# New orders of the VectorE, ScalarE and GpSimd work within a group, and of all engines in the last two groups, in a graph attention kernel

**Profile.** One profiled execution on the slowest core, in us unless ns is written; L12 is line 12 of the kernel. 1 busy time (PEld: TensorE's weight loads), 2 busy tenths in 40 slices (PEclk: granted clock), 3 DMA queues, 4 the chain that ended last, 5 costly groups with the idle time before them and its releaser, 6 DMA issues.

```text
span 520.9 us, 9453 instructions
## 1 busy us (share of the span) xinstructions
PE 507.2 (97%) x3183; PEld 395.5 (76%) x3183; DVE 391.7 (75%) x910; ACT 350.9 (67%) x791; POOL 123.5 (24%) x116
## 2 busy tenths in 40 slices
PE   8999999999999999999999999999999999999993
PEld 7978887777868687777868777786868777786771
DVE  4843467788878777887877777887877888887874
ACT  4645264857667684867758585766768486779763
POOL 0033111230402132230312223040212223022113
PEclk9999999999999999999999999999999999999998
DMA  8790405053270817235090725427071623501334
GB/s 295 135 219 6 77 0 82 1 103 141 34 209 0 197 45 159 83 62 180 7 232 2 161 81 89 153 33 209 0 178 63 143 99 60 183 21 42 142 121 161
DMA packets 152247, 54.81 MB, mean 105 GB/s; under 512 B 133796, under 2 KB 133796, under 8 KB 152228
## 3 DMA queue, kind: packets, MB, share of 16 engines
q1 hardware_dynamic: 152064, 54.54, 40.3%
q10 hardware_dynamic: 164, 0.03, 0.0%
HBM read 37.78 MB, written 16.78 MB: 105 GB/s over the span
## 4 chain that ended last, share of the span: by engine, by line
PE 73%; DVE 20%; issue 4%; ACT 2%; DVEq 0%; ACTq 0%
PE ring L1069 44%; PE p_bank L1112 11%; PE o_bank L1138 6%; PE ring L1091 5%; DVE att L785 4%; DVE k_sb L799 3%; PE ring L1004 3%; DVE y L733 3%; DVE row_scale L792 2%; DVE xt_raw L707 2%; DVE att L795 2%; DVE deg L786 2%; ACT k_turned L516 2%; PE p_bank L978 1%; PE o_bank L978 1%
## 5 line engine op out<-in xcount | busy, mean ns | idle before, releaser
L378 POOL TENSOR_TENSOR xt_lo<-xt_raw,xt_hi 128x512 fp32r<-128x512 f32 x64 | 84.8, 1329 | 118.8 <-ACT xt_hi L473 118.8
L483 ACT COPY y<-ring 64x512 f32<-64x512 f32 x160 | 92.8, 580 | 20.2 <-PE ring L1069 17.4
L1069 PE MATMUL ring<-wvo_hi,xt_lo 128*128 128x512 f32 x256 | 101.0, 394 | 3.1 <-ACT k_turned L516 3.1
L1069 PE MATMUL ring<-xt_hi,tri_hi 128*128 128x512 f32 x256 | 101.5, 396 | 0.0
L1069 PE MATMUL ring<-wvo_hi,xt_hi 128*128 128x512 f32 x256 | 100.2, 391 | 0.0
L1069 PE MATMUL ring<-xt_lo,tri_hi 128*128 128x512 f32 x256 | 99.7, 390 | 0.0
L1069 PE MATMUL ring<-xt_hi,tri_lo 128*128 128x512 f32 x256 | 99.7, 390 | 0.0
L1069 PE MATMUL ring<-wvo_lo,xt_hi 128*128 128x512 f32 x256 | 99.6, 389 | 0.0
L733 DVE COPY y<-ring 64x512 f32<-64x512 f32 x96 | 65.7, 684 | 20.8 <-PE ring L1069 19.7
L810 DVE SCALAR_TENSOR_TENSOR x_res<-o_bank,x_res 128x512 f32<-128x512 f32 x58 | 40.0, 689 | 35.4 <-PE o_bank L1138 35.0
L1112 PEld LDWEIGHTS p_bank<-y,xt_raw 128*64 128x64 f32 x1024 | 55.6, 137 | 11.8 <-issue 11.8
(11 more groups left out here) (115 smaller groups left out, 656.1 us busy)
## 6 DMA issues: line engine op xcount, KB each, us to landing
x_in<-in_x_dram SPq DMA_DIRECT2D x64, 256.0 KB, 4.4
x_res<-in_x_dram SPq DMA_DIRECT2D x16, 1024.0 KB, 5.0
out_dram<-x_res SPq DMA_DIRECT2D x64, 256.0 KB, 2.9
x_res<-in_L_gnn_W_lang_dram SPq DMA_DIRECT2D x4, 256.0 KB, 3.4
x_in<-in_L_gnn_W_O_dram SPq DMA_DIRECT2D x4, 256.0 KB, 4.9
x_res<-in_L_gnn_W_grav_dram SPq DMA_DIRECT2D x4, 256.0 KB, 5.9
xt_raw<-in_L_gnn_W_V_dram SPq DMA_DIRECT2D x4, 256.0 KB, 6.1
mask<-in_adj_dram ACTq DMA_DIRECT2D x2, 16.0 KB, 5.2
```

Source lines behind the costliest of these rows:

```text
L378: nc.gpsimd.tensor_tensor(xt_lo[parity][:, c, :], xt_raw[parity][:, c, :], xt_hi[parity][:, c, :], ALU.subtract).then_inc(xt_lo_done, 1)
L483: done = nc.scalar.copy(dst, bank_of(i, use, winding)[rows, :])
L1069: done = nc.tensor.matmul(dst[:], lhs_t, rhs, start=m == 0 and not begun, stop=m == len(terms) - 1)
```

**Starting point.**

| what | value |
|---|---|
| time, median of 3 runs | 522.13 us (521.85 to 522.35) |
| the profiled execution | 522.68 us, its span 520.9 us |
| granted TensorE clock, mean | 0.995 of full speed |
| PE busy | 507.2 us, 97% |
| DVE / ACT / POOL busy | 391.7 (75%) / 350.9 (67%) / 123.5 us (24%) |
| chain that ended last, by engine | PE 73%, DVE 20%, issue 4%, ACT 2% |

**Computes.**

```python
z_l, z_g, v = h @ W_lang.T, h @ W_grav.T, h @ W_V.T
zn = z_l / max(norm(z_l), EPS)
A_l = max(zn @ zn.T, 0) * not_eye
d2 = max(sq + sq.T - 2 * z_g @ z_g.T, 0)          # sq: row sums of z_g * z_g
A_g = exp(-d2 / (2 * sigma * sigma)) * not_eye
K_l, K_g = row_stochastic(A_l * adj), row_stochastic(A_g * adj)
K = sigmoid(gate) * K_l + (1 - sigmoid(gate)) * K_g
x = layernorm(x + (K @ v) @ W_O.T)
```

**Patch.** It reorders instructions; none is added or removed. In a group, VectorE turns x's last chunk after K is mixed and makes the third turn before `cosines`; ScalarE rounds x's chunks later, behind the exponential, and crosses K ahead of the third rounding. GpSimd's `inverse_norms` moves from the end of one group to the start of the next. In `wind_down` all lists are made anew; TensorE takes the first inner product of A in the middle of u1, B_'s inner products after u2 and not in its middle, and the first part of A's attention in the middle of B_'s u0. The two `wind_down` lists of ScalarE and VectorE are cut here.

```diff
@@ -388,13 +388,14 @@
                                         ALU.pow).then_inc(rstd_ready, 1)
 
             def body(i, parity, finish=True, close=True):
+                if finish:
+                    inverse_norms(i - 1)
                 if close:
                     inverse_deviations(i - 2)
                 transposed_lo(i + 1, 1 - parity, 0)
                 transposed_lo(i + 1, 1 - parity, 1)
                 transposed_lo(i + 1, 1 - parity, 2)
                 transposed_lo(i + 1, 1 - parity, 3)
-                inverse_norms(i)
 
             def normalize(t):
 
@@ -403,9 +404,10 @@
                                         shift[:, t:t + 1], ALU.mult, ALU.add).then_inc(pool_normed, 1)
 
             def wind_down():
-                inverse_deviations(Z - 1)
+                inverse_norms(Z)
                 transposed_lo(B_, 1, 0)
                 transposed_lo(B_, 1, 1)
+                inverse_deviations(Z - 1)
                 transposed_lo(B_, 1, 2)
                 transposed_lo(B_, 1, 3)
                 inverse_norms(A)
@@ -536,32 +538,31 @@
 
                 take_here("y", 0)
                 take_here("y", 2)
-                if finish:
-                    cross_p(i - 1, 1)
                 take_here("y", 3)
                 if close:
                     squares(i - 2, parity, 3)
-                transposed_hi(i + 1, 1 - parity, 0)
                 take_here("y", 4)
                 if finish:
+                    cross_p(i - 1, 1)
                     cross_rows(i - 1)
                 take_here("y", 6)
                 if finish:
                     exponential(i - 1)
+                if close:
+                    normalize(parity, 0, i - 1)
+                transposed_hi(i + 1, 1 - parity, 0)
                 transposed_hi(i + 1, 1 - parity, 1)
                 if close:
-                    normalize(parity, 0, i - 1)
                     normalize(parity, 1, i - 1)
+                    normalize(parity, 2, i - 1)
+                if finish:
+                    cross_k(i - 1)
                 transposed_hi(i + 1, 1 - parity, 2)
-                if close:
-                    normalize(parity, 2, i - 1)
                 take_here("u", 0)
                 transposed_hi(i + 1, 1 - parity, 3)
-                if finish:
-                    cross_k(i - 1)
-                take_here("u", 2)
                 if close:
                     normalize(parity, 3, i - 1)
+                take_here("u", 2)
                 copy_p(i, 0, finish)
                 if finish:
                     squares(i - 1, 1 - parity, 0)
@@ -582,50 +583,50 @@
                 of_a("y", 2)
                 cross_p(Z, 1)
                 of_a("y", 3)
+                cross_rows(Z)
+                exponential(Z)
+                of_a("y", 4)
                 squares(Z - 1, 0, 3)
-                cross_rows(Z)
                 transposed_hi(B_, 1, 0)
+                of_a("y", 6)
                 transposed_hi(B_, 1, 1)
-                of_a("y", 4)
-                of_a("y", 6)
-                exponential(Z)
                 of_a("u", 0)
+                transposed_hi(B_, 1, 2)
+                cross_k(Z)
+                copy_p(A, 0)
+                transposed_hi(B_, 1, 3)
                 normalize(0, 0, Z)
-                copy_p(A, 0)
-                cross_k(Z)
-                transposed_hi(B_, 1, 2)
-                transposed_hi(B_, 1, 3)
+                normalize(0, 1, Z)
                 copy_p(A, 1)
-                normalize(0, 1, Z)
                 cross_p(A, 0)
-                normalize(0, 2, Z)
                 of_b("y", 0)
                 squares(Z, 1, 0)
+                of_b("y", 2)
+                cross_p(A, 1)
...
@@ -836,37 +837,35 @@
                     take(i, parity, *use)
 
                 take_here("y", 1)
-                if finish:
-                    add_turned(i - 1, 1)
+                turn_squares(i + 1, 1 - parity, 0)
                 if close:
                     add_residual(i - 2, parity, 3)
-                turn_squares(i + 1, 1 - parity, 0)
                 if finish:
                     spread_norms(i - 1)
                 if close:
                     layer_variance(T * (i - 1))
-                if finish:
-                    clamp_distances(i - 1)
                 turn_squares(i + 1, 1 - parity, 1)
                 take_here("y", 5)
+                if finish:
+                    add_turned(i - 1, 1)
+                    clamp_distances(i - 1)
+                turn_squares(i + 1, 1 - parity, 2)
+                if finish:
+                    cosines(i - 1, after_att)
+                take_here("y", 7)
                 if close:
                     layer_shift(i - 1)
                 if finish:
-                    cosines(i - 1, after_att)
-                take_here("y", 7)
-                if finish:
                     row_sums(i - 1, after_att)
-                turn_squares(i + 1, 1 - parity, 2)
-                turn_squares(i + 1, 1 - parity, 3)
-                if finish:
                     row_scales(after_att)
                     scale_rows(after_att)
                     mix_kernels(after_att)
                 take_here("u", 1)
+                turn_squares(i + 1, 1 - parity, 3)
+                take_here("u", 3)
                 if finish:
                     add_residual(i - 1, 1 - parity, 0)
                     add_residual(i - 1, 1 - parity, 1)
-                take_here("u", 3)
                 diagonals(i, 0)
                 turn_p(i, 0)
                 if finish:
@@ -886,65 +885,65 @@
 
                 of_a("y", 1)
                 turn_squares(B_, 1, 0)
-                add_residual(Z - 1, 0, 3)
+                spread_norms(Z)
                 turn_squares(B_, 1, 1)
                 add_turned(Z, 1)
-                spread_norms(Z)
+                clamp_distances(Z)
+                add_residual(Z - 1, 0, 3)
+                turn_squares(B_, 1, 2)
+                turn_squares(B_, 1, 3)
+                cosines(Z, after_z)
+                row_sums(Z, after_z)
                 layer_variance(T * (Z))
-                turn_squares(B_, 1, 2)
-                layer_shift(Z)
-                clamp_distances(Z)
+                row_scales(after_z)
                 of_a("y", 5)
-                cosines(Z, after_z)
                 of_a("y", 7)
-                row_sums(Z, after_z)
-                row_scales(after_z)
                 scale_rows(after_z)
                 mix_kernels(after_z)
+                of_a("u", 1)
+                layer_shift(Z)
                 diagonals(A, 0)
...
@@ -952,12 +951,12 @@
                 layer_variance(T * B_ + 1, T, T + 1)
                 add_residual(B_, 1, 2, winding=True, at=T)
                 layer_variance(T * B_ + 2, T + 1, T + 2)
+                layer_shift(A + 2, T, T + 1)
                 add_residual(B_, 1, 3, winding=True, at=T)
-                layer_shift(A + 2, T, T + 1)
                 layer_variance(T * B_ + 3, T + 2, T + 3)
+                layer_shift(A + 3, T + 1, T + 2)
                 normalize(0)
                 layer_variance(T * B_ + 4, T + 3, T + 4)
-                layer_shift(A + 3, T + 1, T + 2)
                 layer_shift(A + 4, T + 2, T + 3)
                 layer_shift(A + 5, T + 3, T + 4)
                 normalize(1)
@@ -1175,15 +1174,9 @@
                     fill(B_, 1, *use, halfway=halfway, winding=True)
 
                 def between_a1():
-                    attend(Z, 1, 0)
-
-                def between_a2():
-                    inner_products(B_, 1, 0, winding=True)
-                    inner_products(B_, 1, 1, winding=True)
-                    inner_products(B_, 1, 2, winding=True)
-                    inner_products(B_, 1, 3, winding=True)
-
-                def between_a3():
+                    inner_products(A, 0, 0, winding=True)
+
+                def between_b0():
                     attend(A, 0, 0, winding=True)
 
                 begin(A, 0, winding=True, waited=True)
@@ -1195,23 +1188,27 @@
                 of_a("y", 6)
                 of_a("y", 7)
                 of_a("u", 0)
-                inner_products(A, 0, 0, winding=True)
+                of_a("u", 1, halfway=between_a1)
                 inner_products(A, 0, 1, winding=True)
                 inner_products(A, 0, 2, winding=True)
+                attend(Z, 1, 0)
                 inner_products(A, 0, 3, winding=True)
-                of_a("u", 1, halfway=between_a1)
                 begin(B_, 1, winding=True)
-                attend(Z, 1, 1)
                 of_b("y", 1)
                 of_b("y", 2)
+                attend(Z, 1, 1)
                 of_b("y", 3)
                 of_b("y", 4)
                 of_b("y", 5)
                 of_b("y", 6)
                 of_b("y", 7)
-                of_a("u", 2, halfway=between_a2)
-                of_a("u", 3, halfway=between_a3)
-                of_b("u", 0)
+                of_a("u", 2)
```

(93 more changed lines are left out.)

**Estimate beforehand.** The prediction took TensorE, busy for 97% of the span, as the bound. It summed 522.1 - 6.4 (twelve stops for K) + 0.5 (the end) = 516.2 us and predicted 516.3 us, range 514.6 to 519.6.

**After the run.** Change in run time: -1.2%.

The changed kernel takes 515.85 us (median of 4, 515.37 to 516.47) against 522.03 us (median of 4) for the kernel before: a ratio of 0.9882, 95% interval 0.9864 to 0.9899. It is 1.2% faster. The prediction said 516.3 us, 514.6 to 519.6.

The account below looks back on a forecast made before the run.

Parts of the forecast that it names:

- The price of a stop: TensorE, last matmul of u3 waiting for K: each stop costs about 0.53 us, twelve cost 6.4 us, all gone.
- K about 2 us earlier: Repeated group: K ready about 2 us earlier, more than the 0.53 us needed, so all twelve stops go.
- Why K was late: VectorE: two turns of x, 1.31 us, stand in K's chain; the mask multiplication will still meet GpSimd's low halves.
- The end: Last two groups: no gain, up to 1 us lost to a tail where B_'s K starts later; 0.5 us in the sum.
- Low halves later, at no cost: GpSimd's low halves come some 3 us later; TensorE needs them only after the inner products, so it should be free.
- The way to a slower kernel: Late low halves stop TensorE 0.6 us before each group, remade end adds 1 us: 523.5 us; slower given 0.06.

**Why the prediction was right, and where a step of it missed.**

**The main cause.** The kernel is 6.2 us faster because TensorE no longer stops for K ahead of the last matmul of u3 in twelve groups. Each stop cost 0.53 us: from the last but one matmul of u3 to the attention it was 1.07 us and is now 0.54 us, and the repeated part of TensorE's timeline went from 357.46 to 351.12 us, 12 x 0.53 us. With K made late again in the changed kernel, by 2.3 us of extra VectorE work per group (the sum that makes K done six times), the twelve stops came back with 0.72 us each and the time was 524.08 us, against 522.50 us for the kernel before.

**The price of a stop.** The prediction took 0.53 us from the timeline and not the 0.26 us (3.1/12) that the table of waits gives, and so 6.4 us in all. The repeated part shows 6.34 us. The table counts the time from the modelled end of the matmul before; what is lost is the shift of the start of what follows, which one reads by comparing the same step with and without a wait.

**K about 2 us earlier.** It is 2.10 us earlier, measured from the copy of y7 to the start of K's crossing (9.59 us before, 7.49 us after). 0.5 us of it would have done; some 1.6 us are room that the time doesn't show.

**Why K was late: the step that was named too narrowly.** The prediction put the lateness down to two turns of x in K's chain and expected the mask's multiplication to go on meeting GpSimd's low halves, perhaps two of them. The turns are 1.23 us of the 2.10. The other 0.9 us are meetings: the mask's multiplication fell from 1.78 to 0.68 us and the sum into k_sb from 1.39 to 0.43 us, while the clamp of deg (the row sums) rose from 0.17 to 1.20 us. The mask met no low half at all: the change itself puts ScalarE's roundings behind a normalization that waits for VectorE, so the first low half began 1.52 us after the mask. Moving only ScalarE's roundings of x behind the exponential, with both turns left in K's chain, brought K 2.5 us earlier in six groups and 1.7 us in the other six, and took 515.75 us; moving only the turns (and K's crossing ahead of the last rounding) took 515.69 us. Each part alone gives the whole gain, so neither can be called the cause of it; the second to come finds no stop left to remove. A run in which the turns leave and every meeting stays as it was has not been tried; by the durations (1.23 us against the 0.53 us needed) it should do too.

**The end.** The prediction allowed up to 1 us of loss there and put 0.5 us into its sum. That term was too large: from group A's y1 to the last attention TensorE takes 59.66 us in the old order and 59.52 us in the new, and the time after that is 10.82 and 10.96 us. With the old end under the new group the kernel took 515.84 us. The remade end is worth nothing either way. With this term at nothing the sum is 515.7 us (it was 516.2, and the forecast said 516.3), against 515.85 us measured.

**Low halves later, at no cost.** As the prediction had it, the last low half comes some 3 us later: in the group read it ends 11.95 us after the copy of y7 begins (at 350.14 us), against 8.47 us before (at 350.97 us), and TensorE has no wait for it. The way to a slower kernel that the prediction named, a stop for the low halves ahead of each group, did not come. Its price, 523.5 us, was added up wrongly: by its own terms it is 522.1 - 6.4 + 12 x 0.6 + 1 = 523.9 us.

**What to carry to other kernels.**

When one engine is busy for 97% of the span, look for the wait that returns in every iteration, and price it by comparing the same two instructions with and without it; the idle time in the table of waits was half of it here (0.26 against 0.53 us). Then ask how late the producer is, not how much of its work can be moved: here 0.5 us was missing, three reorderings gave between 1.7 and 2.5 us, and all ended within 0.2 us of one time. Before moving work, look at the durations of the same instruction over the run: the multiplication that took 1.78 us in one place and 0.68 us in another was being held by another engine, and shifting that engine's work helped here as much as shortening the chain.

**What the runs showed of the hardware.**

VectorE and GpSimd hold each other up on some instructions, and which of them is held depends on which starts first. The run with only ScalarE's roundings moved shows both orders, in two groups that follow each other (start, us, engine, line, what):

```profile
309.56 1.29 POOL L378 TENSOR_TENSOR xt_lo<-xt_raw,xt_hi 128x512 fp32r<-128x512 f32 x1 [4.05 <-ACT xt_hi L473]
309.61 1.80 DVE L785 TENSOR_TENSOR att<-att,mask 128x512 f32<-128x512 f32 x1
...
338.87 0.68 DVE L785 TENSOR_TENSOR att<-att,mask 128x512 f32<-128x512 f32 x1
338.91 1.79 POOL L378 TENSOR_TENSOR xt_lo<-xt_raw,xt_hi 128x512 fp32r<-128x512 f32 x1 [4.13 <-ACT xt_hi L473]
```

Where GpSimd's subtraction began 0.05 us ahead, it took 1.29 us and VectorE's multiplication with the mask 1.80 us. Where the multiplication began 0.04 us ahead, it took 0.68 us and the subtraction 1.79 us. A small instruction is held as well: in the changed kernel a clamp of 128x8 elements took 1.20 us beside a subtraction, against 0.17 us before. A reciprocal there (0.20 us) was not stretched beside GpSimd, and neither were a reduction (0.69 us) and the 32x32 turns of x (1.31 us for two) with the roundings moved.

The Trainium skill's page "SBUF — State Buffer", in the section "SBUF: two separate sides", says that VectorE and GpSimd share one pair of ports by an exclusive lock, that whichever starts first has it for its whole instruction while the other blocks, and that on VectorE this concerns instructions in a two-port mode and, against a GpSimd instruction that reads SBUF, those with two SBUF inputs. This case's traces agree: the two-input multiplication was held or did the holding, 1.80 us against 0.68 us. The clamp has one input; no run here shows in which mode it ran.
